# Widening the summed third of the count rows from SBUF, part on ScalarE, with three row buffers and a lag of three

**Profile.** One profiled execution on the slowest core, in us unless ns is written; L12 is line 12 of the kernel. 1 busy time (PEld: TensorE's weight loads), 2 busy tenths in 40 slices (PEclk: granted clock), 3 DMA queues, 4 the chain that ended last, 5 costly groups with the idle time before them and its releaser, 6 DMA issues.

```text
span 4135.9 us, 59814 instructions
## 1 busy us (share of the span) xinstructions
PE 3774.8 (91%) x17331; PEld 2948.2 (71%) x17331; DVE 3061.5 (74%) x5526; ACT 2479.4 (60%) x4705; POOL 1381.2 (33%) x2017
## 2 busy tenths in 40 slices
PE   0128889999999999999899999999999999999999
PEld 0116578888888644555588888888888888887887
DVE  9989956577677677887668767766866876786685
ACT  1118756656656787787565655565565565566655
POOL 0021135533545320000362343244244234456624
PEclk9999999999999999999899999999999999999999
DMA  2019964544543322222143344344444334433444
GB/s 63 0 52 381 364 224 125 141 130 124 144 128 107 95 69 76 70 66 56 46 114 107 107 130 120 108 125 122 111 120 122 110 104 130 119 97 108 114 133 135
DMA packets 234209, 496.24 MB, mean 120 GB/s; under 512 B 32579, under 2 KB 100924, under 8 KB 227223
## 3 DMA queue, kind: packets, MB, share of 16 engines
q1 hardware_dynamic: 213084, 432.93, 36.6%
q0 software_dynamic: 7856, 53.36, 3.6%
q10 hardware_dynamic: 12938, 6.05, 0.7%
HBM read 409.83 MB, written 43.87 MB: 110 GB/s over the span
## 4 chain that ended last, share of the span: by engine, by line
PE 50%; issue 0%; DVE 0%; POOL 0%; ACT 0%; ACTq 0%; POOLq 0%; DVEq 0%
PE ps L2170 40%; PE ps L2288 3%; PE ps L2289 3%; PE ps L2291 1%; PE ps L2290 1%; PE ps L2332 1%; PE ps L2313 0%; PE ps L2318 0%; PE ps L2274 0%; PE ps L2202 0%; PE ps L2208 0%; PE ps L2193 0%; ACT wide L2017 0%; PE ps L2185 0%; POOL inv L2072 0%
## 5 line engine op out<-in xcount | busy, mean ns | idle before, releaser
L2170 PE MATMUL ps<-wide,hi 128*128 128x512 f32 (+2 forms) x5537 | 2139.0, 389 | 26.2 <-issue 11.0
L2170 PE MATMUL ps<-wide,lo 128*128 128x512 f32 (+2 forms) x5537 | 2078.2, 379 | 0.0
L2017 DVE CAST wide<-ring 128x1536 fp32r<-128x1536 uint8 (+2 forms) x1274 | 1311.1, 1029 | 560.8 <-PE ps L2170 555.1
L2170 PEld LDWEIGHTS ps<-wide,hi 128*128 128x128 f32 x5537 | 1043.0, 188 | 230.8 <-issue 32.9
L2170 PEld LDWEIGHTS ps<-wide,lo 128*128 128x128 f32 x5537 | 1044.8, 189 | 186.1
L2017 ACT CAST wide<-ring 128x768 fp32r<-128x768 uint8 (+1 forms) x1274 | 1153.1, 905 | 4.3 <-DMA ring<-count 3.0
L2384 ACT CAST hi<-high 128x128 fp32r<-128x128 f32 x1274 | 381.6, 300 | 991.5 <-PE ps L2170 616.2
L2109 POOL TENSOR_TENSOR lo<-hN,high 128x128 fp32r<-128x128 f32 x686 | 567.7, 831 | 757.9 <-PE ps L2170 469.2
L2109 POOL TENSOR_TENSOR lo<-hB,high 128x128 fp32r<-128x128 f32 x588 | 497.5, 847 | 763.3 <-PE ps L2170 543.9
L2166 PE MATMUL ps<-hN,hB 128*128 128x512 f32 (+1 forms) x1274 | 525.3, 569 | 5.6 <-DVE aggT L2347 4.2
L2377 ACT ACTIVATE hN<-aggT,source_scores 128x512 f32<-128x512 f32 (+1 forms) x637 | 428.8, 695 | 118.1 <-PE ps L2166 86.9
(11 more groups left out here) (247 smaller groups left out, 3498.5 us busy)
## 6 DMA issues: line engine op xcount, KB each, us to landing
ring<-count SPq DMA_DIRECT2D x490, 320.0 KB, 2.9
ring<-count SPq DMA_DIRECT2D x441, 256.0 KB, 2.6
ring<-count SPq DMA_DIRECT2D x490, 224.0 KB, 2.5
wide<-count POOLq DMA_DIRECT2D x49, 1024.0 KB, 5.7
count<-aggT SPq DMA_DIRECT2D x49, 800.0 KB, 5.1
xN<-in_x ACTq DMA_DIRECT2D x1, 2744.0 KB
out<-xN SPq DMA_DIRECT2D x1, 1064.0 KB
out<-xN SPq DMA_DIRECT2D x1, 896.0 KB
```

Of the source, the lines that this page charges most:

```text
L2017: return copy(wide[:, g % WIDE_SLOTS, c0:c1].rearrange("p (t u f) -> p t u f", u=2, f=P), rows[:, g % row_slots, c0:c1].rearrange("p (t f ...
L2170: ins = e.matmul(ps[:, c, 0:size], part[:, g % CUT_SLOTS, :], wide[:, g % WIDE_SLOTS, w0:w0 + size], start=k == 0 and part is hi, stop=k = ...
```

**Old kernel.**

| what | value |
|---|---|
| time, median of 3 runs | 4136.42 us (4136.1 to 4143.45) |
| the profiled execution: time, span | 4137.52 us, 4135.9 us |
| TensorE, VectorE, ScalarE, GpSimd busy over the whole span | 91%, 74%, 60%, 33% |
| the fill: first `apart` of VectorE starts, last `apart`-`left`-`right` round done | 290.28 us, 533.87 us |
| the fill: last move of a row's 128 columns and last copy of a state done | 541 us |
| the fill: the four additions of line 602 end; the next stage's loads are issued | 554.2 us, 555.10 us |
| the load with widening, HBM to `wide`: bytes written, issue to landing | 1024 KB, 5.7 us |
| the store of a row: issue to landing | 800 KB, 5.1 us |
| GpSimd's queue (the widening loads alone), share of the 16 DMA engines over the span | 3.6% |
| ScalarE's cast of 128x128 f32 (line 654) | 291 ns |

**Task.**

```python
edge_index = jnp.stack([src, dst])
h = jnp.maximum(_layernorm(x, axis=-1), 0.0)
for i in range(3):
    agg = jax.ops.segment_sum(h[src], dst, num_segments=6250)
    h = h + agg
    h = jnp.maximum(_bn(h @ W1[i] + b1[i], ...), 0.0)
    h = jnp.maximum(_bn(h @ W2[i] + b2[i], ...), 0.0)
# three more layers with a segment_sum over the same edges, one of them run five times
```

**Patch.** Four things change in the fill. The row goes into one of three buffers instead of two. The first 256 of the 2,048 columns of the summed third are widened into `wide` by a copy on ScalarE, once per block, after the third group's move. The other 1,792 are widened by GpSimd's DMA as before, but read from the row buffer in SBUF instead of from HBM, as soon as three of the four groups have been moved, with no wait for the store. The products of a block's sum run three blocks after the block instead of four. A row buffer is now free when its store, its copy and its widening transfer are done. At the end, the additions of line 602 wait for the stores and copies out of the buffer that they overwrite, and SyncE waits for all stores.

```diff
--- before.py
+++ after.py
@@ -79,7 +79,9 @@
 GATE_SLOTS = 11
 EARLY = 1
 EARLY_BANK = 4
-EARLY_LAG = 4
+EARLY_LAG = 3
+EARLY_COPIED = PAIR
+ROW_BUFFERS = 3
 EARLY_CUT = 2
 EARLY_SLOTS = 4
 CODE_SLOTS = 4
@@ -540,8 +542,10 @@
     pieces = SUMS[EARLY]
     width = sum(size for _, size in pieces)
     codes_each = NCHUNK * RUN
+    c0 = THIRD_PAIRS[EARLY][0] * PAIR
+    last_group = -(-(c0 + width) // (PER * PAIR))
     assert len(pieces) == groups == 4
-    names = ["left", "apart", "right", "mm", "out", "spread", "normal", "turned", "state", "high", "hi", "lo", "summed", "whole",
+    names = ["left", "apart", "right", "mm", "out", "spread", "normal", "turned", "state", "high", "hi", "lo", "summed", "whole", "copied",
              *[f"loaded{j}" for j in range(EARLY_SLOTS)]]
     with ExitStack() as tmp, stage(nc, *names, held=stored) as (block, s):
         left = [scratch(nc, tmp, f"left{u}", [P, P, NCHUNK], BF16) for u in (0, 1)]
@@ -552,9 +556,10 @@
         hi = scratch(nc, tmp, "hi", [P, CUT_SLOTS, P], F32R)
         lo = scratch(nc, tmp, "lo", [P, CUT_SLOTS, P], F32R)
         early = slice(THIRDS[EARLY][0] * P, sum(THIRDS[EARLY]) * P)
-        rows = [net.aggT[:, c0:c0 + ROW // 4].bitcast(U16) for c0 in (0, early.stop)]
+        rows = [net.aggT[:, c0:c0 + ROW // 4].bitcast(U16) for c0 in (0, early.start, early.stop)]
+        assert len(rows) == len(stored) == ROW_BUFFERS
         codes_by = net.aggT[:, ROW // 4:ROW // 4 + CODE_SLOTS * codes_each // 2].bitcast(I16)
-        assert early.start >= ROW // 4 + CODE_SLOTS * codes_each // 2 and early.stop + ROW // 4 <= NP and early.stop - early.start == width
+        assert early.start >= ROW // 4 + CODE_SLOTS * codes_each // 2 and early.stop + ROW // 4 <= NP and early.stop - early.start == width >= ROW // 4
 
         def of_block(table, k, run):
             row = table[:, k * NCHUNK * run:(k + 1) * NCHUNK * run]
@@ -596,6 +601,8 @@
                     e.tensor_tensor(lo[:, j % CUT_SLOTS, :], source(j), high[:, j % EARLY_SLOTS, :].bitcast(F32), ALU.subtract)\
                         .then_inc(s["lo"], 1)
             e.wait_ge(s["state"], NB)
+            e.wait_ge(stored[1], 16 * len(range(1, NB, ROW_BUFFERS)))
+            e.wait_ge(s["copied"], NB)
             for c, (w0, size) in enumerate(pieces):
                 o = slice(early.start + w0, early.start + w0 + size)
                 e.wait_ge(s["whole"], c + 1)
@@ -629,6 +636,7 @@
                         if g == 0:
                             e.wait_ge(s["hi"], j + 1)
                             e.wait_ge(s["lo"], j + 1)
+                            e.wait_ge(s["copied"], j + 1)
                             e.wait_ge(s[f"loaded{j % EARLY_SLOTS}"], j // EARLY_SLOTS * 16 + 16)
                         for part in (hi, lo):
                             ins = e.matmul(ps[:, EARLY_BANK + g, 0:size], part[:, j % CUT_SLOTS, :], wide[:, j % EARLY_SLOTS, w0:w0 + size],
@@ -641,10 +649,10 @@
         @block.scalar
         def _(e):
             def spread(k):
-                b0, b1, c0 = k * NCHUNK, (k + 1) * NCHUNK, k % CODE_SLOTS * codes_each
+                b0, b1, o = k * NCHUNK, (k + 1) * NCHUNK, k % CODE_SLOTS * codes_each
                 if k >= CODE_SLOTS:
                     e.wait_ge(s["apart"], k - CODE_SLOTS + 1)
-                e.copy(codes_by[:, c0:c0 + codes_each].rearrange("p (b q) -> p b q", q=RUN),
+                e.copy(codes_by[:, o:o + codes_each].rearrange("p (b q) -> p b q", q=RUN),
                        code_of[:, b0:b1].rearrange("p (b a) -> p b a", a=1).to_broadcast([P, NCHUNK, RUN])).then_inc(s["spread"], 1)
 
             def cut(j):
@@ -658,18 +666,27 @@
             for k in range(NB):
                 e.activation(source(k), net.xN[:, k * P:(k + 1) * P], ACT.Relu, scale=inv[:, k:k + 1],
                              bias=off[:, k:k + 1]).then_inc(s["normal"], 1)
-                if k >= 2:
-                    e.wait_ge(stored[k % 2], 16 * (k // 2))
+                if k >= ROW_BUFFERS:
+                    j = k - ROW_BUFFERS
+                    e.wait_ge(stored[k % ROW_BUFFERS], 16 * (k // ROW_BUFFERS))
+                    e.wait_ge(s["copied"], j + 1)
+                    e.wait_ge(s[f"loaded{j % EARLY_SLOTS}"], j // EARLY_SLOTS * 16 + 16)
                 for g in range(groups):
                     t0, t1 = PER * g, min(PER * g + PER, NCHUNK)
                     bank = g % 2 * 2
                     e.wait_ge(s["mm"], groups * k + g + 1)
-                    e.activation(rows[k % 2][:, t0 * P:t1 * P], ps[:, bank:bank + 2, :].rearrange("p b f -> p (b f)")
+                    e.activation(rows[k % ROW_BUFFERS][:, t0 * P:t1 * P], ps[:, bank:bank + 2, :].rearrange("p b f -> p (b f)")
                                  [:, 0:(t1 - t0) * P], ACT.Copy, scale=-1.0).then_inc(s["out"], 1)
                     if g == 0 and k + 1 >= EARLY_LAG:
                         cut(k + 1 - EARLY_LAG)
                     if g == 1 and k + 2 < NB:
                         spread(k + 2)
+                    if g == 2:
+                        e.wait_ge(s["out"], groups * k + 2)
+                        if k >= EARLY_SLOTS:
+                            e.wait_ge(s["summed"], k - EARLY_SLOTS + 1)
+                        e.copy(wide[:, k % EARLY_SLOTS, 0:EARLY_COPIED], rows[k % ROW_BUFFERS].bitcast(U8)[:, c0:c0 + EARLY_COPIED])\
+                            .then_inc(s["copied"], 1)
                 e.wait_ge(s["turned"], k + 1)
                 e.copy(net.hT[:, k * P:(k + 1) * P], ps[:, TURN, 0:P]).then_inc(s["state"], 1)
             for j in range(NB + 1 - EARLY_LAG, NB):
@@ -677,19 +694,20 @@
 
         @block.gpsimd
         def _(e):
-            t0 = THIRD_PAIRS[EARLY][0]
             for k in range(NB):
-                e.wait_ge(stored[k % 2], 16 * (k // 2 + 1))
                 if k >= EARLY_SLOTS:
                     e.wait_ge(s["summed"], k - EARLY_SLOTS + 1)
-                e.dma_start(wide[:, k % EARLY_SLOTS, :], count[k * P:(k + 1) * P, t0 * PAIR:t0 * PAIR + width])\
+                e.wait_ge(s["out"], groups * k + last_group)
+                e.dma_start(wide[:, k % EARLY_SLOTS, EARLY_COPIED:width], rows[k % ROW_BUFFERS].bitcast(U8)[:, c0 + EARLY_COPIED:c0 + width])\
                     .then_inc(s[f"loaded{k % EARLY_SLOTS}"], 16)
 
         @block.sync
         def _(e):
             for k in range(NB):
                 e.wait_ge(s["out"], groups * (k + 1))
-                e.dma_start(count[k * P:(k + 1) * P, :], rows[k % 2].bitcast(U8)).then_inc(stored[k % 2], 16)
+                e.dma_start(count[k * P:(k + 1) * P, :], rows[k % ROW_BUFFERS].bitcast(U8)).then_inc(stored[k % ROW_BUFFERS], 16)
+            for u in range(ROW_BUFFERS):
+                e.wait_ge(stored[u], 16 * len(range(u, NB, ROW_BUFFERS)))
 
 
 def count_anything(nc, net, src, dst, count, more):
@@ -2744,7 +2762,7 @@
             norm_factors(ch, vec, bn)
             norm_rows(ch)
 
-        stored = [nc.alloc_semaphore(f"count_stored{u}_{nc.next_id()}") for u in (0, 1)]
+        stored = [nc.alloc_semaphore(f"count_stored{u}_{nc.next_id()}") for u in range(ROW_BUFFERS)]
         roots = [(bn[:, 0, :], vec[:, 4, :]), (rows_bn[:, 6, :], rows_bn[:, 4, :])]
         build_counts(nc, net, a["src"], a["dst"], count, many[:, :], (matrices, vectors, directs, a["x"]), (roots, factor_work), stored)
         early.close()
```

**Forecast.** The prediction took VectorE to set the fill's pace. About 5 us less over the fill and about 7 us less at its end made 12 us, 0.3%, giving 4124.5 us, between 4116 and 4135, with chance 0.66 for faster.

**Outcome.** New time over old: 0.9973, so close to no change.

The changed kernel takes 4125.13 us (median of 7 runs, 4124.94 to 4127.06) against 4136.42 us before (median of 7, 4129.77 to 4143.45). The ratio is 0.9973, with a 95% interval of 0.9962 to 0.9985: about 11 us faster, 6 to 16 us by the interval. Timed again it was 4126.59 us against 4135.41 us, a ratio of 0.9978 (0.9968 to 0.9987).

The account below looks back on a forecast made before the run.

Parts of the forecast that it names:

- its cause: In the fill, the third buffer takes away ScalarE's 17.5 us wait for stores, behind which TensorE's products ran late and VectorE idled.
- The steady part: Over the whole fill, VectorE's pace goes from 4.97 us to 4.85 us a block, about 5 us less.
- The end of the fill: Last transfer starts before the row is complete, TensorE finds all but the last block's data there: about 7 us less.
- keep their durations: At the end of the fill, products and additions take as long as before; no separate size given.
- what follows the fill only moved forward: Behind the fill, the remaining work only moves forward; no separate size given.
- ScalarE's copy fits: In the fill, the copy adds an estimated 0.4 us a block; ScalarE's 4.43 us still fits under VectorE.
- The way to the other side: Widening from SBUF paces the fill at 5.3 us a block, 16 us more, about 4146 us; chance of slower 0.09.
- The premise that the DMA engines were full: In the fill, DMA engines run at a share of about 1.0; widening takes 3.0 us a block, an eighth goes.

**Why the time came out as predicted, and which steps were mis-sized.**

The prediction was 4124.5 us, faster, and the kernel took 4125.13 us. Its direction and its cause hold. Two of its terms had the wrong size and their errors nearly cancel, so that the sum came this close is partly luck.

In what follows the fill is the stage that builds the count rows, VectorE's stretch runs from its first comparison to its last mark there, and the end of the fill from that mark to the issue of the next stage's loads.

**The main cause is the third row buffer.** Before, ScalarE waited for the store of the row two blocks back (30.8 us in the fill in one trace, 21.9 us in another), its moves out of PSUM came late, TensorE's products behind them too (24.0 us of waiting in the first trace), and VectorE, which sets the pace, waited 8.7 us for those. With the third buffer alone, the load still from HBM, ScalarE's wait for stores is gone and VectorE's stretch of the fill is 233.6 and 234.2 us in two traces, against 243.3 and 238.3 us before and 233.5 to 233.8 us with the whole change. On one chip the third buffer alone took 4129.39 us where before took 4135.41 us and the whole change 4126.59 us: 6.0 of 8.8 us. In another set of runs it took 4130.58 us against 4135.07 us.

Two buffers were not too few all the time. From 350 to 400 us of the first trace of before, and from 477 to 531 us of the second, VectorE had no idle time with two buffers either. ScalarE waited for a store in 17 and 13 of the 49 blocks, and where it did, it mostly did again soon after.

**The steady part was mis-sized.** The prediction took 4.85 us a block for what VectorE could reach, where before took 4.97 us, and wrote 5 us less over the fill; over 49 blocks that step is 5.9 us. The 4.85 us has no row of its own: it lies beside 4.83 us, which divides 145 us of busy time by a rounded 30 blocks. VectorE's real pace is 4.78 us a block, and it stood in the trace of before, wherever VectorE did not wait:

```profile
519.53 1.83 DVE L579 TENSOR_TENSOR apart<-marks_by,aggT 128x3200 int16<-128x3200 int16 x1
...
524.31 1.82 DVE L579 TENSOR_TENSOR apart<-marks_by,aggT 128x3200 int16<-128x3200 int16 x1
...
529.09 1.82 DVE L579 TENSOR_TENSOR apart<-marks_by,aggT 128x3200 int16<-128x3200 int16 x1
```

These are three neighbouring comparisons in the timeline of before, 4.78 us apart. In the trace that the prediction used, the stretch fell by 9.6 us. In a second trace of before it was already 5.0 us shorter, so that on the mean of the traces (240.8 to 233.7 us) the term is 7.1 us.

**The end of the fill was mis-sized the other way.** The prediction expected 7 us there, because the last widening would start before its row is complete, without waiting for the store, and the products and additions would keep their durations. The last widening is issued earlier, 4.6 us behind VectorE's last mark instead of 11.0 us, but not ahead of the last store. ScalarE moves a row in four parts and the widening need wait for three of them only, but the fourth takes just 0.28 us, and the two transfers are issued within 0.04 us of each other. So the widening runs beside that store, on the same DMA engines. In the first trace 7.2 us pass from its issue to the product that waits for it, and TensorE stands still for 3.9 us of them (7.2 us again in the second trace, 5.7 us in the third). With the last store held back until the transfer had landed, 3.9 us passed from its issue to that product. The products did not keep their durations either. Behind the wait of 3.9 us the eight that were left took 3.75 us at a granted clock of 0.50, the lower of TensorE's two levels (1.2 GHz); with the store held back, and 0.6 us of standing still, they took 2.1 us at 1.00 (2.4 GHz). Before, sixteen products behind a wait of 3.1 us took 5.3 us, the first six of them at 0.50. The end fell from 21.5 us to 17.2 us in the pair of traces, and from 19.7 to 16.5 us on the mean (two traces of before, three of after): 3.2 us. The Trainium skill, "DMA: Bandwidth & Descriptors", section "Queues, rings and completion order", says that each DMA engine takes turns between the queues that have work for it, a packet at a time. The 5.7 to 7.2 us with the store in flight and the 3.9 us without it agree with engines that are shared; that they are shared by the packet, no run here shows.

**The sum.** 7.1 and 3.2 us make 10.3 us of fill, against 12 us predicted and 11.3 and 8.8 us measured in two timings. The first pair of traces alone would have misled: its fill shrank by 13.9 us, but the sort ahead of it took 5.2 us more in the trace of after. That belongs to the execution. Before, profiled again, began its fill at 297.02 us, later than after did. Behind the fill the span was 3,577 to 3,582 us in all eleven traces, in no order that follows the kernels, so what follows the fill only moved forward.

**ScalarE's copy fits**, as predicted. It takes 0.413 us, ScalarE is busy 136.1 of 150 us, and VectorE none the less never waits there. It also gains nothing that was measured: without it, and with all 2,048 columns in the transfer, the kernel took 4127.08 us, and VectorE's stretch was 234.1 us.

**The way to the other side** was that the widening from SBUF would hold the rows and pace the fill, at 5.3 us a block, a price that no row gave. Landing did take longer, 6.5 us for 896 KB against 5.7 us for 1,024 KB before. That is not shown to lie at SBUF as the source: with the third buffer alone the load of 1,024 KB from HBM landed in 6.7 us, and without the copy the same bytes from SBUF in 6.6 us. With three buffers ScalarE does not wait for the transfer. With two buffers it happens: ScalarE waited 36.9 us for the widening transfers and the kernel took 4146.3 us, 11 us more than before. The premise that the DMA engines were full was no guide: with the third buffer alone their share was 1.08 and VectorE had no idle time.

**What the way from SBUF is worth.** The way from SBUF, the copy and the shorter lag (a block's sum three blocks behind it instead of four) together bring about 2.8 us beyond the buffer. The shorter lag by itself is a loss: with three buffers, a lag of three and the load from HBM the kernel took 4163.6 us, as TensorE waited 32.4 us for loads that start after a store. The lag of four with the widening from SBUF was not tried, so how the 2.8 us divide between the two stays open.

**What to carry to other kernels.**

Count how long a buffer is held, from its first write to the landing of its last reader, and divide by the pace of the engine that limits the stage; take the longest landing of the trace and not the median. Here ScalarE's moves into a row take 3.5 us and the store landed after 3.3 to 7.6 us, 5.1 us in the median. By the median a row is held 8.6 us, within two blocks of 4.78 us; by the longest 11.1 us, beyond them. So two buffers were enough in some stretches and too few in others. A second reader without a third buffer was too much even by the median: 3.8 us to the issue of the widening transfer and 6.1 us to its landing, and that kernel was slower than before. Read the pace that the limiting engine can reach from neighbouring instructions in a stretch where it doesn't wait, not from a busy share over a rounded count. A transfer moved forward so that it overlaps another can land later for that: price it with both in flight.

**What was not expected of the hardware.**

- A DMA share of 1.08 over 50 us slices went with a VectorE that never waited, and shares of 0.87 to 0.92 with the two kernels that waited most (two buffers; the lag of three with the load from HBM). Here the share did not say whether anything waited.
- In the sort, VectorE stood still for 5 to 7 us in all, in waits of 0.2 to 2.3 us among small operations that depend on each other, in ten of the eleven traces, whatever the kernel; the fill began at 290.28 us in one and at 295.35 to 297.02 us in the others. In both cases GpSimd was issuing indirect transfers at the time, 1.25 us apart. The cause was not tried.
- The end of the changed kernel's fill was 17.2, 17.1 and 15.3 us in three traces. In the third the product that waits for the last transfer started 5.7 us after the transfer's issue, where it was 7.2 us in the two others, and TensorE stood still for 2.0 us instead of 3.9 us. Why the same transfer beside the same store took 1.5 us less is open. In all three most of the last products stand 0.43 us apart behind the wait, where those ahead of it stand 0.23 us apart; the granted clock over them was 0.50, 0.50 and 0.56.
